# Scatters of the routed rows moved to chunks 20 to 31 and 0 to 11, and the row maxima split into parts after one transpose

**Trace summary.** One profiled execution on the slowest core, in us unless ns is written; L12 is line 12 of the kernel. 1 busy time (PEld: TensorE's weight loads), 2 busy tenths in 40 slices (PEclk: granted clock), 3 DMA queues, 4 the chain that ended last, 5 costly groups with the idle time before them and its releaser, 6 DMA issues. The chain is left out here.

```text
span 1311.4 us, 23941 instructions
## 1 busy us (share of the span) xinstructions
PE 1144.8 (87%) x5739; PEld 665.6 (51%) x5740; DVE 810.4 (62%) x2070; ACT 600.7 (46%) x1487; POOL 656.9 (50%) x679
## 2 busy tenths in 40 slices
PE   4589576999999797989997999489999999999967
PEld 1355212344434242434433466368888878888732
DVE  4466376977888787887872335135555555555756
ACT  1245223666676564647575532134444444444400
POOL 0010021535377667777778866335555555555500
PEclk9889757999999898989999999889999999999979
DMA  6968994854557557392612494567555555555698
GB/s 148 179 220 275 231 125 76 103 83 66 83 96 153 106 115 139 97 165 78 138 65 97 156 422 159 182 221 246 167 169 162 169 170 167 166 166 168 242 363 350
DMA packets 121236, 219.08 MB, mean 167 GB/s; under 512 B 19577, under 2 KB 94928, under 8 KB 117988
## 3 DMA queue, kind: packets, MB, share of 16 engines
q1 hardware_dynamic: 96972, 157.36, 49.0%
q0 software_dynamic: 19968, 56.67, 12.6%
q10 hardware_dynamic: 4224, 4.19, 0.9%
HBM read 126.77 MB, written 95.56 MB: 170 GB/s over the span
## 5 line engine op out<-in xcount | busy, mean ns | idle before, releaser
L705 DVE TENSOR_REDUCE at_nm<-at_s 128x1 f32<-128x512 f32 x512 | 327.4, 684 | 108.6 <-PE at_s L1145 103.5
L946 ACT ACTIVATE at_pr<-at_st 128x512 f32<-128x512 f32 x512 | 284.6, 596 | 152.9 <-PE at_st L1159 131.8
L1482 POOL DMA_INDIRECT y<-ex_y,ex_wi x224 | 220.5, 985 | 194.3 <-issue 112.2
L1066 POOL TENSOR_TENSOR at_pr<-at_pr,weights 128x436 f32<-128x436 f32 (+1 forms) x192 | 214.1, 1121 | 169.7 <-ACT at_pr L946 167.3
L1145 PE MATMUL at_s<-weights 96*128 96x512 bf16 x512 | 208.9, 414 | 39.4 <-DVE at_nm L705 17.2
L1574 PE MATMUL ex_up<-weights,ex_xT 128*128 x896 | 235.5, 386 | 6.0 <-issue 6.0
L1159 PE MATMUL at_st<-weights 111*128 111x512 bf16 x512 | 199.2, 397 | 21.8 <-ACT at_pr L946 11.1
L1086 POOL DMA_INDIRECT slots<-rt_rows,rt_slots x192 | 190.3, 991 | 51.4 <-issue 45.8
L1574 PEld LDWEIGHTS ex_up<-weights,ex_xT 128*128 128x128 f32 x896 | 167.5, 191 | 42.0 <-issue 20.4
L1503 ACT ACTIVATE ex_sg<-ex_up 128x128 f32<-128x128 f32 x224 | 62.2, 278 | 210.7 <-PE ex_up L1574 210.7
L1179 PE MATMUL at_o<-at_pr,at_vt 128*32 128x512 f32 x1024 | 141.2, 624 | 13.1 <-POOL at_pr L1066 13.1
(11 more groups left out here) (167 smaller groups left out, 1267.7 us busy)
## 6 DMA issues: line engine op xcount, KB each, us to landing
ex_x<-slots SPq DMA_DIRECT2D x224, 160.0 KB, 2.3
weights<-parts SPq DMA_DIRECT2D x192, 128.0 KB
weights<-y SPq DMA_DIRECT2D x16, 1536.0 KB, 13.4
parts<-pr_parts SPq DMA_DIRECT2D x8, 1536.0 KB, 5.6
weights<-in_experts SPq DMA_DIRECT2D x8, 1536.0 KB, 22.0
slots<-rt_padrow SPq DMA_DIRECT2D x33, 160.0 KB, 1.8
pr_x<-in_x SPq DMA_DIRECT2D x8, 512.0 KB, 8.0
pr_cT<-in_ctxT SPq DMA_DIRECT2D x8, 512.0 KB, 8.1
```

What stands on the lines that cost most here:

```text
L705: v.reduce_max(nm[:, j:j + 1], sp_[j % 3][:, :], X, negate=True).then_inc(c["mx"].sem, 1)
L946: s.activation(pr[k % 4][:, j, :], st_[m % 3][:, :], ACT.Exp).then_inc(c["ex"].sem, 1)
L1066: g_.tensor_tensor(pr[k % 4][:, :, lo:hi], pr[k % 4][:, :, lo:hi], near[:, h_:h_ + 2, at:at + hi - lo], ALU.mult).then_inc(c["mul"].sem, 1)
L1482: g.indirect_dma_start(sc["y"], bass.IndirectOffsetOnAxis(ap=wi[u][:, 1:2].bitcast(U32), axis=0), y[u % YR][:, :], None, bounds_check=NY - ...
```

**Old kernel.**

- median of 3 runs: 1311.85 us
- profiled execution: 1313.21 us, span 1311.4 us
- TensorE matmul: 1144.8 us busy (87%)
- VectorE: 810.4 us (62%)
- GpSimd: 656.9 us (50%)
- ScalarE: 600.7 us (46%)
- mean granted TensorE clock: 0.937

**Reference program.**

```python
def attention(hidden, kv_states):                 # B, S, E = 8, 512, 256; 16 heads of 16
    scores = jnp.einsum('bhsd,bhkd->bhsk', q, k) + bias
    attn = jax.nn.softmax(scores, axis=-1)        # the row maximum is subtracted
    return jnp.einsum('bhsk,bhkd->bshd', attn, v).reshape(B, S, E) @ Wo

def ffn(x):
    xf = x.reshape(-1, 256)
    scores = jax.nn.sigmoid(xf @ gate_weight.T)
    ...                                           # 4 of 8 groups, then 6 of 32 experts: topk_idx, weights tw
    routed = sum over experts of combine[:, e] * expert_e(xf)
    return routed + shared(xf)

x = x + attention(layernorm(x), ctx)
x = x + ffn(layernorm(x))
```

**Modification.** The 24 scatters of a batch stood at chunks 20 to 31 without 23 and 27 (ten), and at chunks 0 to 16 of the next batch without 3, 8 and 13 (fourteen). They now stand at chunks 20 to 31 (twelve) and 0 to 11 (twelve). The maxima were split by VectorE into three bf16 parts (five steps), then each part was transposed by TensorE and ScalarE copied the three together out of PSUM. Now TensorE transposes the fp32 maxima once, and VectorE makes the three parts from PSUM (four steps, the remainder kept in PSUM), one or more chunks later than its first step stood before. ScalarE's copy is gone.

```diff
-RT_SCATTERS = [k for k in range(RT_SCATTER, CH) if k not in (23, 27)]
-RT_FIRST = len(RT_SCATTERS)
-RT_SCATTERS_ON = [k for k in range(17) if k not in (3, 8, 13)]
+RT_FIRST = CH - RT_SCATTER
...
                 v.wait_ge(c["s"].sem, c["s"].value(n, j + 1))
-                if j == 0:
-                    v.wait_ge(c["nm"].sem, c["nm"].value(n - 1))
+                if j % NH2 == 0:
+                    v.wait_ge(c["nmp"].sem, c["nmp"].value(n - 1, j // NH2 + 1))
...
             def split_max(n, i):
-                k, at = c["nm"], slice(NH2 * i, NH2 * (i + 1))
-                v.wait_ge(c["mx"].sem, c["mx"].value(n, NH2 * (i + 1)))
-                v.wait_ge(c["nmp"].sem, c["nmp"].value(n - 1, i + 1))
-                v.tensor_copy(nmb[:, 0, at], nm[:, at]).then_inc(k.sem, 1)
-                v.wait_ge(k.sem, k.value(n, 5 * i + 1))
-                v.tensor_sub(nmr[:, 0, at], nm[:, at], nmb[:, 0, at]).then_inc(k.sem, 1)
-                v.wait_ge(k.sem, k.value(n, 5 * i + 2))
-                v.tensor_copy(nmb[:, 1, at], nmr[:, 0, at]).then_inc(k.sem, 1)
-                v.wait_ge(k.sem, k.value(n, 5 * i + 3))
-                v.tensor_sub(nmr[:, 1, at], nmr[:, 0, at], nmb[:, 1, at]).then_inc(k.sem, 1)
-                v.wait_ge(k.sem, k.value(n, 5 * i + 4))
-                v.tensor_copy(nmb[:, 2, at], nmr[:, 1, at]).then_inc(k.sem, 1)
+                k, whole, left_ = c["nmT"], mp[0:NH2, 0, :], mp[0:NH2, 1, :]
+                v.wait_ge(c["nmp"].sem, c["nmp"].value(n, i + 1))
+                v.wait_ge(c["nm_out"][i].sem, c["nm_out"][i].value(n - 1))
+                v.tensor_copy(nmT[:, i, 0, :], whole).then_inc(k.sem, 1)
+                v.wait_ge(k.sem, k.value(n, 4 * i + 1))
+                v.tensor_sub(left_, whole, nmT[:, i, 0, :]).then_inc(k.sem, 1)
+                v.wait_ge(k.sem, k.value(n, 4 * i + 2))
+                v.tensor_copy(nmT[:, i, 1, :], left_).then_inc(k.sem, 1)
+                v.wait_ge(k.sem, k.value(n, 4 * i + 3))
+                v.tensor_sub(nmT[:, i, 2, :], left_, nmT[:, i, 1, :]).then_inc(k.sem, 1)
...
-                    if k == second_half_at(first)[0]:
+                    if k == second_half_at(first)[2]:
                         split_max(n, 1)
+                    if not last and k == AT_MAX_BACK + 1:
+                        split_max(n + 1, 0)
...
-                    if not last and k == AT_MAX:
-                        split_max(n + 1, 0)
...
-            def nmT_out(n, i):
-                s.wait_ge(c["nmp"].sem, c["nmp"].value(n, i + 1))
-                s.wait_ge(c["nm_out"][i].sem, c["nm_out"][i].value(n - 1))
-                s.copy(nmT[:, i, :, :].rearrange("c t q -> c (t q)"), mpb[0:NH2, 0:3 * P]).then_inc(c["nmT"].sem, 1)
...
-                    if n >= 3 and k in RT_SCATTERS_ON:
-                        scatter(n - 3, RT_FIRST + RT_SCATTERS_ON.index(k))
-                    if n >= 2 and k in RT_SCATTERS:
-                        scatter(n - 2, RT_SCATTERS.index(k))
+                    if n >= 3 and k < TB * TOPK - RT_FIRST:
+                        scatter(n - 3, RT_FIRST + k)
+                    if n >= 2 and k >= RT_SCATTER:
+                        scatter(n - 2, k - RT_SCATTER)
...
             def maxima_back(n, i, misc_free):
-                t.wait_ge(c["nm"].sem, c["nm"].value(n, 5 * (i + 1)))
+                t.wait_ge(c["mx"].sem, c["mx"].value(n, NH2 * (i + 1)))
                 misc_free()
                 stand_alone(t, passed)
-                for p in range(3):
-                    last = t.transpose(mpb[0:NH2, p * P:(p + 1) * P], nmb[:, p, NH2 * i:NH2 * (i + 1)], identb[:, :])
-                last.then_inc(c["nmp"].sem, 1)
+                t.transpose(mp[0:NH2, 0, :], nm[:, NH2 * i:NH2 * (i + 1)], ident[:, :]).then_inc(c["nmp"].sem, 1)
```

More of the change, by code:

```diff
@@ L462, in attend_counts @@
         v_in=count("at_v_in", 16), v=count("at_v", H // 4), v_ones=sem("at_v_ones"),
-        s=count("at_s", NS), mx=count("at_mx", NS, 3), nm=count("at_nm", 10), nmp=count("at_nmp", 2), nmT=count("at_nmT", 2),
+        s=count("at_s", NS), mx=count("at_mx", NS, 3), nmp=count("at_nmp", 2), nmT=count("at_nmT", 8),
         st=count("at_st", 2 * CH), ex=count("at_ex", 2 * CH), mul=count("at_mul", sum(ON_POOL)), pv=count("at_pv", CH // 2),
@@ L484, in score_tiles @@
     return [(1, 2 * k), (1, 2 * k + 1)]
-AT_MAX, AT_MAX_BACK = CH // 2 - 1, CH // 2 + 2
+AT_MAX_BACK = CH // 2 + 2
 def second_half_at(first):
@@ L504 @@
 RT_COUNT, RT_KEYS, RT_SCATTER = 16, (18, 19), 20
-RT_SCATTERS = [k for k in range(RT_SCATTER, CH) if k not in (23, 27)]
-RT_FIRST = len(RT_SCATTERS)
-RT_SCATTERS_ON = [k for k in range(17) if k not in (3, 8, 13)]
-assert RT_FIRST + len(RT_SCATTERS_ON) == TB * TOPK
+RT_FIRST = CH - RT_SCATTER
 TAIL_O, TAIL_ON, TAIL_COUNT, TAIL_WO, TAIL_STATS, TAIL_XN, TAIL_XT, TAIL_LG = 1, (3, 4), 5, (6, 7), 8, 10, (11, 12), 13
@@ L573, in attend @@
         x1 = [sb(f"x1_{u}", [P, TB, E]) for u in range(2)]
-        nm, nmr, nmb, nmT = sb("nm", [P, NS]), sb("nmr", [P, 2, NS]), sb("nmb", [P, 3, NS], BF16), sb("nmT", [NH2, 2, 3, P], BF16)
+        nm, nmT = sb("nm", [P, NS]), sb("nmT", [NH2, 2, 3, P], BF16)
         gate, wsh, wsd = rt("gate", [P, EC, NE]), rt("wsh", [P, EC, 2 * SI]), rt("wsd", [P, SI // P, E])
@@ L604, in attend @@
         mp = ps("m", [P, TB, P])
-        mpb = mp[:, :, :].rearrange("p a b -> p (a b)").bitcast(BF16)
         flat_m = mp[:, :, :].rearrange("p a b -> p (a b)")
@@ L627, in maxima @@
             def maxima(n, i):
-                sp.wait_ge(c["nmT"].sem, c["nmT"].value(n, i + 1))
+                sp.wait_ge(c["nmT"].sem, c["nmT"].value(n, 4 * (i + 1)))
                 sp.dma_start(sc["negmax"][n:n + 1, :, NH2 * i:NH2 * (i + 1)].rearrange("o t c q -> (o c) t q"),
@@ L926, in _ @@
                 row_max(0, j)
-            split_max(0, 0)
             for j in range(NH2, NS - 4 * CATCH_UP):
+                if j == NH2 + 2:
+                    split_max(0, 0)
                 row_max(0, j)
@@ L1014, in batch @@
                             v_out(n + 1, (10, 18, 26).index(k))
[L1015 to L1018, removed]
                     exp(n, k)
@@ L1053, in _ @@
             near_part(2)
-            nmT_out(0, 0)
             for n in range(B):
@@ L1286, in batch @@
                     if k == second_half_at(first)[1]:
-                        maxima_back(n, 1, lambda: t.wait_ge(c["nmT"].sem, c["nmT"].value(n, 1)) if first else
+                        maxima_back(n, 1, lambda: t.wait_ge(c["nmT"].sem, c["nmT"].value(n, 4)) if first else
                                     t.wait_ge(c["on"].sem, c["on"].value(n - 1, 3)))
@@ L1318, in read @@
                             elif g == 1 and not last:
-                                t.wait_ge(c["nmT"].sem, c["nmT"].value(n + 1, 1))
+                                t.wait_ge(c["nmT"].sem, c["nmT"].value(n + 1, 4))
                             elif g == 1:
```

**After the run.** The kernel now needs 2.3% less time.

The kernel after takes 1280.51 us (median of 4 runs, 1277.52 to 1281.8) against 1311.43 us before (1309.26 to 1316.21): ratio 0.9767, 95% interval 0.9743 to 0.9791, or 31 us less. The profiled execution has a span of 1279.8 us; the busy times of the other engines hardly moved, TensorE's fell from 1144.8 to 1128.7 us, and the mean granted clock rose from 0.937 to 0.948.

The account below looks back on a forecast made before the run. The prediction took TensorE, needing ScalarE's exponentials in order, to set the loop over the batches. It summed 1311.9 - 25.4 (wait) + 3 (GpSimd) - 3 (maxima) = 1286.5 and predicted 1286 us, range 1278 to 1295.

Parts of the forecast that it names:

- the wait goes entirely, 25.4 us: Before the first normalisation (chunk 19) in batches 3 to 7: ScalarE's wait for scatters to land vanishes, -25.4 us.
- the issue at chunk 16: ScalarE's 25.4 us wait arises because the last scatter is issued at chunk 16 and the rows are rewritten at chunk 19.
- a denser run on GpSimd costs 3 us: Chunks 20 to 31: two more scatters, 1.0 us each, where value products already wait for GpSimd; +3 us over six batches.
- The feared case: GpSimd falls behind 1.3 us per added scatter and chunk, VectorE's wait adds 0.5 us fifteen times: about 1319 us; slower 0.02.
- the maxima give 3 us: At the maxima splits: VectorE saves perhaps 0.6 us, fifteen times, a third reaching TensorE: -3 us.
- VectorE's new wait for the transpose: At the maxima splits: VectorE's wait for TensorE's transpose should be short, since VectorE is mostly behind; no separate size given.

**Why the prediction was right: one wait for a transfer, and terms that were each a little off.**

**The main cause.** ScalarE rewrites the normalised rows at chunk 19 and must first see the last scatter of the same buffer land. Before, that scatter was issued at chunk 16, and ScalarE stood still five times, 25.4 us in all. Now it is issued at chunk 11, before a burst of loads that begins at chunk 16, and the wait is gone. With the scatter chunks changed alone the kernel took 1279.95 us, ratio 0.9763, the whole gain (1280.51 us, 0.9767). With the change complete but one scatter of 24 put back at chunk 16 it took 1304.96 us: 24.5 of the 31 us given back by one transfer per batch.

**The step "the wait goes entirely, 25.4 us".** Right in kind, and too small in size. The scatter change alone gave 31.2 us (1279.95 us against 1311.11 of the kernel before, measured beside it). The prediction had the rest in its hands: it saw that the stretch from chunk 3 to chunk 19 was 7.9 us longer in batch 4 than in batch 2, 6.7 us for the wait and 1.2 for the scatters' load, and put only the wait into its sum. With the scatters moved alone all of it went: the stretch took 32.5 us in each of batches 3 to 6, as in batch 2. Over the five batches it shrank by 8.0, 7.9, 7.6, 4.1 and 3.5 us, 31.2 us in all, of which the waits were 25.4.

Most of the other 5.8 us is one wait of TensorE for VectorE, just before the last scatter. It was 2.24 us in each of batches 3 to 6 and is 1.17 us with the scatters moved, 4.3 us in all; VectorE was held by a subtraction that took 1.71 us with a scatter in that chunk and 0.97 without. The rest was not traced further. TensorE's waits for GpSimd fell as well (weight loads 23.3 us instead of 35.6), and are in part the same time.

**The clock.** In batch 4 TensorE's granted clock was 0.50 (1.2 GHz) between about 512 and 522 us before, and a matmul took 0.61 us instead of 0.38; with the scatters moved the batch is at 1.00 throughout, before it had 0.92. The Trainium skill, *TensorE: Matmul & The Clock Gate*, Part 1, says that TensorE's clock is set by how busy it has lately been; the trace agrees in that the clock fell while TensorE had little to do and rose again once it was busy. The clock does not account for the surplus, though. With one scatter put back at chunk 16 it fell in the same way, and a wait of 8.7 us made that batch only 7.6 us longer.

**Why the wait was that long.** The prediction took the issue at chunk 16 as the reason. That is half of it. Twelve loads of query and key stacks begin at the same chunk and fill the DMA engines (share of the windows 1.10 to 1.17 by the profile's own count) until they are done. With the scatter issued 9.2, 7.4 or 6.4 us after the first load in batch 4 of three kernels, ScalarE could go on 15.8, 15.5 and 15.3 us after that load: nearly the same moment each time. With those loads put off to chunk 22 and the scatters as before, ScalarE's wait was 12.6 us instead of 25.4 and the kernel took 1299.55 us; it kept the other loss, TensorE's wait for VectorE (2.2 us a batch). With the new way of the maxima and the old scatters, GpSimd issued the last scatter some 2 us sooner after the start of the loads (7.4 instead of 9.2 us), but it took 8.1 us to land instead of 6.5, and as ScalarE arrived sooner its wait grew to 35.0 us. The Trainium skill, *DMA: Bandwidth & Descriptors*, section "Issuing engines are not separate DMA queues", says that transfers issued from GpSimd and from the sync engine run on the same 16 DMA engines and interleave; the trace agrees: ScalarE went on 2.7 us after the issue without the loads, 6.5 and 8.1 us with them.

**The step "a denser run on GpSimd costs 3 us".** Missed: the cost is not there. From chunk 19 of batch 2 to chunk 3 of batch 3, where the scatters now stand in every chunk from 20 on, ScalarE took 31.40 us before and 31.41 us with the scatters moved alone. TensorE waited less for GpSimd over the kernel, not more. The feared case, 1.3 us for each added scatter and a time of 1319 us, did not come near. The count of scatters is the same; they only left the chunks where GpSimd also does the normalisation's steps and waits for VectorE's statistics.

**The step "the maxima give 3 us".** Missed in the kernel as changed: beside the moved scatters they gave nothing. With the old scatters the new maxima took the kernel to 1306.42 us, 4.7 us less, and with the new scatters 1280.51 against 1279.95 us, no difference. What they save in the middle they lose at the start. VectorE's slow step, the subtraction that took up to 1.71 us, fell to 0.29 us, and with the split out of the way at chunk 15 GpSimd's wait for the statistics went from 14.1 to 3.6 us; a batch in the steady part takes 63.5 us instead of the 64.3 of the scatters alone (254.1 and 257.1 us over four batches). That 3 us and more is given back at the start. There the first split stands behind two row maxima whose scores wait for stacks still being loaded; VectorE idles 10.7 us with the transposed maxima ready, the transfers queued behind them leave later, and chunk 0 begins at 212.14 us instead of 207.20 before and 206.32 with the scatters alone. With that split moved ahead it begins at 207.06, and the kernel took 1275.1 us. The prediction said that VectorE's new wait for the transpose would be short; it was, and the wait it missed was another one, for the two scores ahead of it.

**The time.** 1286 us predicted, 1280.5 measured, within 1278 to 1295. The forecast held because its largest term was read from the trace. The others helped by luck: +3 was nothing and -3 was nothing, so these two misses cancelled, and what is left is that 25.4 was 31.2.

**What to carry to other kernels.**

A wait for a transfer is read with everything that is in flight at the same time: move either the transfer ahead of the burst or the burst behind it, and check that issuing it sooner really lets it land sooner. A line in the list of waits is not the price of its cause: here 25.4 us of waits went with 31.2 us of time, and in another kernel 32.3 us of the same wait went with 24.5. Where a batch without the cause is in the trace, compare the whole stretch with that batch and put all of the difference into the sum. When an in-order engine's step is moved behind other work, look at the first pass through the loop as well, where that other work may be waiting for a load.

**What the runs showed of the hardware.**

VectorE's subtraction of two 128 x 32 tensors in SBUF took 0.19 us or up to 1.71 us, depending on GpSimd. Timeline of GpSimd and VectorE in batch 4 of the kernel before:

```profile
503.82 1.01 POOL L1086 DMA_INDIRECT slots<-rt_rows,rt_slots  x1 [0.17 <-issue]
504.87 0.96 POOL L1066 TENSOR_TENSOR at_pr<-at_pr,weights 128x436 f32<-128x436 f32 x1
...
504.18 1.71 DVE L717 TENSOR_TENSOR at_nmr<-at_nmr,at_nmb 128x32 f32<-128x32 f32 x1
```

It ends at 505.89 us, just behind GpSimd's multiplication (505.83). In batch 2, with no scatter in that chunk, it took 0.97 us and again ended with GpSimd's multiplication; with the scatters moved alone, the longest was 0.98 us. After the change the two subtractions of each split, with one input in PSUM, took 278 to 288 ns in all 32 cases, most of them while GpSimd was multiplying. The Trainium skill, *SBUF — State Buffer*, section "Who interferes with whom", says that a VectorE instruction with two SBUF inputs contends with a GpSimd instruction that reads SBUF, and that one with at most one SBUF input outside its 2-port modes does not; the traces agree on both. The longer 1.71 us was seen in four batches, 3 to 6, each time with a scatter being issued and a multiplication behind it. A scatter being issued is not enough by itself: in the kernel before, at five other splits, the same subtraction ran in 0.19 us inside GpSimd's issue. One of them:

```profile
471.25 0.96 POOL L1086 DMA_INDIRECT slots<-rt_rows,rt_slots  x1 [0.30 <-issue]
...
471.94 0.19 DVE L717 TENSOR_TENSOR at_nmr<-at_nmr,at_nmb 128x32 f32<-128x32 f32 x1
```

It began 0.69 us into that issue, the slow one 0.36 us into its own. What sets the two cases apart stays open.
